# A message-passing kernel on one core: edge units multiplied and summed in rounds of three instead of two

## The edit

`RUNS` cuts the 16 units of an iteration into rounds of 3, 3, 2, 3, 3 and 2, so a pair of graphs takes three rounds instead of four. TensorE makes all products of a round, then the small stages, then the sums of the round two before. Eight small stages now share six rounds: transposing the messages stands with transposing `r`, and the node's hidden layer with the variances, for which `r` and the variances move to columns 256 to 383 of `p`. The rings of `z` and `g` have 9 slots in place of 8. `g_done` is counted by unit instead of by two, `sum_done` by round. On ScalarE and VectorE the small stages move to other units, and some waits move ahead of them. The operations themselves, their shapes and their number stay.

```diff
@@ -22,9 +22,10 @@
 SLOT = 32
 GS = 132
-W_LAG = 4
+RUNS = ((0, 3), (3, 6), (6, 8), (8, 11), (11, 14), (14, 16))
+RUN_LAG = 2
 U_RING = 3
-Z_RING = 8
+Z_RING = 9
 X_RING = 4
 
@@ -80,9 +81,9 @@
         return self.unit(u) + 1
 
-    def batch_count(self, b):
-
-        return self.c * (UNITS // 2) + b + 1
+    def run_count(self, r):
+
+        return self.c * len(RUNS) + r + 1
 
 
@@ -463,11 +464,11 @@
                 if (k - 1).exists():
                     act.wait_ge(r_stored, (k - 1).count(16))
-                src = (p[:, 0:128] if k.c else first_r).rearrange("q (pt tq p) -> q p tq pt", pt=8, tq=4)
+                src = (p[:, 256:384] if k.c else first_r).rearrange("q (pt tq p) -> q p tq pt", pt=8, tq=4)
                 nc.scalar.copy(rT[:].rearrange("q p (tq pt) -> q p tq pt", tq=4), src).then_inc(rT_done, 1)
 
             def copy_messages(k, pair):
-                act.wait_ge(sum_done, k.batch_count(4 * pair + 3))
+                act.wait_ge(sum_done, k.run_count(3 * pair + 2))
                 if (k - 1).exists():
                     act.wait_ge(mT_full, (k - 1).count())
@@ -486,12 +487,10 @@
                                      bias=w2[:, BGN_C:BGN_C + 1], scale=w2[:, GN_C:GN_C + 1]).then_inc(g2_done, 1)
 
-            def edge_gelu(k, b):
-
-                for u in (2 * b, 2 * b + 1):
-                    act.wait_ge(z_done, k.unit_count(u))
-                    last = nc.scalar.activation(g[:, u % Z_RING, :, 0:D], z[:, u % Z_RING], ACT.Gelu)
-                last.then_inc(g_done, 1)
+            def edge_gelu(k, u):
+                act.wait_ge(z_done, k.unit_count(u))
+                slot = k.unit(u) % Z_RING
+                nc.scalar.activation(g[:, slot, :, 0:D], z[:, slot], ACT.Gelu).then_inc(g_done, 1)
 
             def lsta_constants(n):
@@ -517,24 +516,27 @@
 
             def iteration(k):
-                for b in range(UNITS // 2):
+                for u in range(UNITS):
                     if k.exists():
-                        if b == 0 and k.c == 0:
+                        if u == 0 and k.c == 0:
                             act.wait_ge(ones_done, 1)
-                        edge_gelu(k, b)
-                    if b == 0 and (k + 2).exists():
+                        edge_gelu(k, u)
+                    if u == 3 and (k + 2).exists():
                         copy_abT(k + 2)
-                    if b == 0 and (k - 1).exists():
+                    if u == 4 and (k - 1).exists():
                         copy_messages(k - 1, 1)
-                    if b == 1 and (k - 1).exists():
-                        copy_mT(k - 1)
-                    if b == 2 and (k + 1).exists():
-                        copy_rT(k + 1)
-                    if b == 4 and k.exists():
+                    if u == 5:
+                        if (k + 1).exists():
+                            act.wait_ge(rT_full, (k + 1).count())
+                        if (k - 1).exists():
+                            copy_mT(k - 1)
+                        if (k + 1).exists():
+                            copy_rT(k + 1)
+                    if u == 11 and (k + 2).exists():
+                        copy_ab(k + 2, p[:])
+                    if u == 12 and k.exists():
                         copy_messages(k, 0)
-                    if b == 5 and (k + 2).exists():
-                        copy_ab(k + 2, p[:])
-                    if b == 6 and (k - 1).exists():
+                    if u == 13 and (k - 1).exists():
                         node_gelu(k - 1)
 
@@ -554,7 +556,7 @@
                 if (k - 1).exists():
                     dve.wait_ge(s_done, (k - 1).count())
-                nc.vector.tensor_scalar(ve[:].rearrange("q a j -> q (a j)"), p[:, 0:2 * N] if k.c else first_v, 0.0, EPS,
+                nc.vector.tensor_scalar(ve[:].rearrange("q a j -> q (a j)"), p[:, 256:256 + 2 * N] if k.c else first_v, 0.0, EPS,
                                         ALU.max, ALU.add).then_inc(ve_done, 1)
 
@@ -613,7 +615,7 @@
                 s, tq = divmod(u, 4)
                 rv = rwa[k.ring(2)][:, s, TILES * tq:TILES * (tq + 1)]
-                nc.vector.tensor_tensor(z[:, u % Z_RING], up[k.unit(u) % U_RING][:],
+                nc.vector.tensor_tensor(z[:, k.unit(u) % Z_RING], up[k.unit(u) % U_RING][:],
                                         rv.unsqueeze(2).to_broadcast([128, TILES, D]), ALU.mult).then_inc(z_done, 1)
 
@@ -669,26 +671,29 @@
             def iteration(k):
                 for u in range(UNITS):
-                    if u == 10 and (k - 1).exists():
-                        dve.wait_ge(stats_done, (k - 1).count())
                     if k.exists():
                         scale(k, u)
...
                         nc.vector.tensor_copy(wc[:], p[:, 0:D])
                         nc.vector.tensor_copy(v_r[:], p[:, D:2 * D]).then_inc(fold_done, 1)
-                    if u == 0 and (k - 2).exists():
+                    if u == 1 and (k - 2).exists():
                         finish(k - 2)
-                    if u == 8 and (k - 1).exists():
-                        node_sum(k - 1)
-                    if u == 9 and (k - 1).exists():
-                        node_stats(k - 1)
-                    if u == 10 and (k - 1).exists():
-                        node_mean(k - 1)
-                    if u == 10 and (k + 2).exists():
-                        variance(k + 2)
-                    if u == 11 and (k + 2).exists():
-                        first_guess(k + 2)
+                    if u == 10:
+                        if (k + 2).exists():
+                            dve.wait_ge(v_full, (k + 2).count())
+                        if (k - 1).exists():
+                            node_sum(k - 1)
+                        if (k + 2).exists():
+                            variance(k + 2)
+                        if (k - 1).exists():
+                            node_stats(k - 1)
+                    if u == 11:
+                        if (k - 1).exists():
+                            dve.wait_ge(stats_done, (k - 1).count())
+                            node_mean(k - 1)
+                        if (k + 2).exists():
+                            first_guess(k + 2)
 
             schedule(iteration)
@@ -739,25 +744,23 @@
                 last.then_inc(u_full, 1)
 
-            def weighted_sum(k, b):
-
-                pe.wait_ge(g_done, k.batch_count(b))
-                if b == 0:
+            def weighted_sum(k, run):
+                if run == 0:
                     pe.wait_ge(wsel_done, k.count())
-                pair = b // 4
-                if b == 4:
+                if run == 3:
                     pe.wait_ge(ms_done[0], k.count())
-                elif b == 0 and (k - 1).exists():
+                elif run == 0 and (k - 1).exists():
                     pe.wait_ge(ms_done[1], (k - 1).count())
                 ws = wsel[k.ring(2)][:].rearrange("q t s -> q (t s)")
-                for u in (2 * b, 2 * b + 1):
+                for u in range(*RUNS[run]):
+                    pe.wait_ge(g_done, k.unit_count(u))
                     tq = u % 4
                     for tl0 in range(2):
...
                             at0 = SLOT * (TILES * u + tile) - 16 * tl0 - 4 * tq
                             last = nc.tensor.matmul(msg[32 * c:32 * c + 32, 0:D + 1], ws[:, at0:at0 + 32],
-                                                    g[:, u % Z_RING, tile, 0:D + 1], start=(u % 8 == 0 and tl0 == 0),
+                                                    g[:, k.unit(u) % Z_RING, tile, 0:D + 1], start=(u % 8 == 0 and tl0 == 0),
                                                     stop=(u % 8 == 7 and tl0 == 1))
                 last.then_inc(sum_done, 1)
@@ -799,29 +802,30 @@
             transpose_r(Quad(0), first_r)
             pe.wait_ge(abT_done, 2)
-            variances(Quad(1), p)
+            variances(Quad(1), p[:, 256:384])
             pe.wait_ge(gmov_const, 2)
 
...
 
                 nxt, two, prev, old = (k + 1).exists(), (k + 2).exists(), k - 1, k - 2
-                for u in range(UNITS):
-                    if k.exists():
-                        if k.unit(u) == 1:
-                            pe.wait_ge(ab_done, 2)
-                        if k.unit(u) == 2:
-                            pe.wait_ge(rT_done, 1)
-                        u_product(k, u)
-                    if u == 1 and k.c == 0:
+                for run, (first, end) in enumerate(RUNS):
+                    for u in range(first, end):
+                        if k.exists():
+                            if k.unit(u) == 1:
+                                pe.wait_ge(ab_done, 2)
+                            if k.unit(u) == 2:
+                                pe.wait_ge(rT_done, 1)
+                            u_product(k, u)
+                    if run == 0 and k.c == 0:
                         pe.wait_ge(w2_loaded, 16)
                         pe.wait_ge(fold_in, 1)
...
```

(41 more changed lines are left out.)

## What the kernel has to compute

```python
def _mlp(x, W1, b1, g, beta, W2, b2):
    h = x @ W1 + b1
    mu = jnp.mean(h, axis=-1, keepdims=True)
    var = jnp.var(h, axis=-1, keepdims=True)
    h = (h - mu) * jax.lax.rsqrt(var + LN_EPS) * g + beta
    h = jax.nn.gelu(h, approximate=False)
    return h @ W2 + b2
...
b, n, d = slots.shape
ei = jnp.broadcast_to(slots[:, :, None, :], (b, n, n, d))
ej = jnp.broadcast_to(slots[:, None, :, :], (b, n, n, d))
edge_feat = jnp.concatenate([ei, ej], axis=-1)
edge_out = _mlp(edge_feat, We1, be1, ge, bge, We2, be2)
mask = 1.0 - jnp.eye(n, dtype=slots.dtype)
w = adjacency * mask
messages = jnp.einsum('bij,bijd->bid', w, edge_out)
node_input = jnp.concatenate([slots, messages], axis=-1)
delta = _mlp(node_input, Wn1, bn1, gn, bgn, Wn2, bn2)
return slots + delta
```

## Where the time went without the edit

| what | before |
|---|---|
| measured time, median of 3 | 747.69 us |
| the profiled execution's own time | 744.66 us |
| its span | 742.4 us |
| TensorE matmul busy | 704.9 us (95%) |
| TensorE weight load busy | 551.2 us (74%) |
| VectorE busy | 674.7 us (91%) |
| ScalarE busy | 602.2 us (81%) |
| GpSimd busy | 471.9 us (64%) |
| mean granted TensorE clock | 0.985 |
| chain that ended last: TensorE's share | 88% |
| product's weight load (L737), x1024 | 180.4 us, mean 196 ns |
| scale (L616), x512 | 604.0 us, mean 1218 ns |
| GELU of the edges (L493), x512 | 527.7 us, mean 1060 ns |
| idle of ScalarE before `ms` (L474), on sums | 53.0 us |

### Its profile

The page is one execution under the profiler, slowest core; times in us unless marked ns, Lnnn a source line. Parts: engine busy times, 40 slices in busy tenths (PEclk is TensorE's granted clock), DMA queues, the critical chain, the costliest instruction groups (busy, mean ns, idle before and its releaser), DMA issues.

```text
span 742.4 us, 25734 instructions
## 1 busy us (share of the span) xinstructions
PE 704.9 (95%) x10916; PEld 551.2 (74%) x10916; DVE 674.7 (91%) x811; ACT 602.2 (81%) x774; POOL 471.9 (64%) x832
## 2 busy tenths in 40 slices
PE   4599999999999999999999999999899999999995
PEld 3477777777777777777777777777777777877773
DVE  6789999989998999899989999899899999999993
ACT  4488879878888888878978888888788988888893
POOL 5846667765667766657765666776657775666712
PEclk9599999999999999999999999999999999999998
DMA  5876766876666777676686676787666687766630
GB/s 183 182 169 152 143 162 150 179 171 151 146 152 153 175 173 164 147 156 152 160 186 159 150 157 141 161 182 173 153 135 152 150 186 170 159 147 143 153 72 15
DMA packets 176306, 114.39 MB, mean 154 GB/s; under 512 B 54848, under 2 KB 165440, under 8 KB 176192
## 3 DMA queue, kind: packets, MB, share of 16 engines
q1 hardware_dynamic: 176192, 112.75, 67.2%
HBM read 81.27 MB, written 31.46 MB: 152 GB/s over the span
## 4 chain that ended last, share of the span: by engine, by line
PE 88%; DVE 4%; DMA 3%; issue 2%; ACT 1%; SPq 0%; POOL 0%; POOLq 0%
PE up L737 37%; PE msg L759 33%; PE p L718 3%; DVE z L616 3%; PE p L700 2%; PE p L788 2%; PE p L775 2%; PE p L776 2%; PE p L701 2%; PE p L707 2%; PE p L705 2%; DMA gmov<-store_ab 1%; DMA xin<-in_xw 1%; PE p L768 1%; PE p L782 1%
## 5 line engine op out<-in xcount | busy, mean ns | idle before, releaser
L616 DVE TENSOR_TENSOR z<-up,rwa 128x1024 f32<-128x1024 f32 x512 | 604.0, 1218 | 43.1 <-PE up L737 40.7
L493 ACT ACTIVATE g<-z 128x1024 f32<-128x1024 f32 x512 | 527.7, 1060 | 61.2 <-DVE z L616 56.2
L737 PE MATMUL up<-gmov,lsta 114*128 114x512 f32 x1024 | 310.1, 424 | 17.7 <-issue 9.9
L759 PE MATMUL msg<-g,wsel 128*32 128x129 f32 x8192 | 279.0, 276 | 0.2 <-ACT g L493 0.2
L737 PEld LDWEIGHTS up<-gmov,lsta 114*128 114x128 f32 x1024 | 180.4, 196 | 89.2 <-issue 68.1
L759 PEld LDWEIGHTS msg<-g,wsel 128*32 128x32 f32 x8192 | 209.7, 109 | 46.6 <-issue 23.8
L400 POOL TENSOR_TENSOR vpe<-mv,eps 128x2 f32<-128x2 f32 x32 | 6.3, 198 | 138.9 <-DVE mv L599 138.9
L474 ACT COPY ms<-msg 128x129 f32<-128x129 f32 x64 | 17.1, 267 | 53.2 <-PE msg L759 53.0
L326 POOL CAST ab_hl<-ab 128x512 fp32r<-128x512 f32 x32 | 19.5, 611 | 58.4 <-ACT ab L460 58.4
L344 POOL TENSOR_TENSOR nt<-nt,ve 128x128 f32<-128x128 f32 x93 | 42.8, 460 | 7.3
L328 POOL TENSOR_TENSOR ab_hl<-ab,ab_hl 128x512 fp32r<-128x512 f32 x32 | 41.4, 1294 | 2.6
(11 more groups left out here) (107 smaller groups left out, 693.4 us busy)
## 6 DMA issues: line engine op xcount, KB each, us to landing
gmov<-store_ab SPq DMA_DIRECT2D x64, 512.0 KB, 5.4
xin<-in_xw SPq DMA_DIRECT2D x32, 576.0 KB, 7.0
store_ab<-ab_hl SPq DMA_DIRECT2D x32, 512.0 KB, 4.0
gmov<-store_ab SPq DMA_DIRECT2D x64, 256.0 KB, 6.0
store_s<-s_hl SPq DMA_DIRECT2D x32, 256.0 KB, 2.7
lsta<-store_s SPq DMA_DIRECT2D x128, 64.0 KB
out_x<-outs SPq DMA_DIRECT2D x32, 128.0 KB, 5.1
store_r<-rT SPq DMA_DIRECT2D x32, 64.0 KB, 1.8
```

The lines of the kernel that those rows point to most:

```text
L493: last = nc.scalar.activation(g[:, u % Z_RING, :, 0:D], z[:, u % Z_RING], ACT.Gelu)
L616: nc.vector.tensor_tensor(z[:, u % Z_RING], up[k.unit(u) % U_RING][:], rv.unsqueeze(2).to_broadcast([128, TILES, D]), ALU.mult).then_inc(z ...
L737: last = nc.tensor.matmul(up[n % U_RING][:, 4 * par:4 * par + 4, :].rearrange("q t f -> q (t f)"), selector[:, h], gmov[pair][0:K_ROWS, 2 ...
L759: last = nc.tensor.matmul(msg[32 * c:32 * c + 32, 0:D + 1], ws[:, at0:at0 + 32], g[:, u % Z_RING, tile, 0:D + 1], start=(u % 8 == 0 and tl ...
```

## Forecast, written ahead of the run

TensorE's matmuls were taken as the bound, with VectorE close behind. Savings of 26 to 36 us, limited by VectorE to 31, less 13 lost again left 18: 747.7 - 18 is about 730 us, range 717 to 746 us.

## Timing with the edit

The edit saved 1.0% of the run time.

The changed kernel takes 739.46 us (median of 6 runs, 738.38 to 739.79) beside 745.71 us for the kernel before (6 runs, 743.32 to 749.47). The ratio is 0.990, with a 95% interval of 0.9876 to 0.9925. The profiled execution took 739.79 us with a span of 737.6 us, 4.8 us under the span before. The forecast was 730 us, counted from a median of 747.69 us over three runs; the six runs put the kernel before 2 us lower.

What follows compares the result with a forecast made beforehand.

Steps and rivals of the forecast that it cites:

- TensorE sets the time: TensorE's matmuls bound the kernel: busy for 95% of the span, 88% of the chain of waits, 21.74 us per iteration.
- Two rounds fewer save 0.8 to 1.1 us per iteration: On TensorE, switching between sums and products costs 0.40 to 0.57 us a round; dropping two saves 26 to 36 us.
- 0.4 us per iteration is lost again, in part to TensorE waiting for the messages' copy: Longer rounds with three product buffers leave VectorE dry and TensorE waiting for the copy at times, losing 13 us in all.
- VectorE limits past 31 us: VectorE waits for products only 0.96 us per iteration, so it becomes the bound once 31 us in all are saved.
- VectorE runs dry where the hidden layer and the variances share a round: In that round VectorE was expected to run out of products most, as part of the 0.4 us lost per iteration.
- The margin to the other side: Copies behind a 1.06 us GELU stall TensorE in two rounds, losing 2.0 us against 1.1 gained: near 765 us; slower 0.14.

## Afterwards

### Why the prediction was wrong in size, and right in direction by luck

**The main cause of the measured 6 us.** The change did not make the usual iteration faster (21.73 us before, 21.75 after). It made the long ones rare. Before, in nine of 28 steady iterations (one quad of four graphs each) TensorE stood at the first product of a quad, 9.0 us in all, because the DMA loads of its operands were issued late, in eight of the nine behind a load that waits for the store of `r` to land. After, two such stops were left in the whole run, 0.53 and 0.35 us, and only the second lies in these 28 iterations. By the traces the 28 iterations take 8.4 us less; the start is 2.5 us and the end 1.0 us longer, which makes the span of the profiled executions 4.8 us shorter, where the medians of all runs lie 6.3 us apart. Issuing the load of `r` behind those loads, in the kernel before and with nothing else changed, took it from 745.3 to 734.4 us, more than the whole change gives. The same line in the changed kernel gave 738.0 beside 739.5 us, so the change had already taken that gain. With the late loads gone from both kernels, the changed one was the slower, by 738.0 to 734.4 us.

**The step that failed.** The prediction summed 31 us saved by fewer switches less 13 us lost again to VectorE and the messages' copy, 18 us net. The runs showed 0.70 us saved and 0.69 us lost again in each iteration, nothing net, so both terms were mis-sized; and the 6 us that were measured came from a term that the sum did not have, the late loads. That the direction came out right is therefore luck. The loads stood in its material: it had 68.1 us of idle time of the products' weight loads in 248 pauses, the longest 8.0 us. Pauses of 0.20 us each would make 49.6 us and the wait at the start 8.0 us, so some 10 us were something else, and the prediction read them as switching.

**"TensorE sets the time": right.** In the changed kernel a wait of TensorE in each iteration costs its full length: with 0.47 us of it removed in each iteration the kernel took 725.8 us in place of 739.5, 13.7 us less.

**"Two rounds fewer save 0.8 to 1.1 us per iteration": over-sized.** By the blocks of four against six products and 32 against 48 sums, a round costs 0.12 + 0.14 = 0.26 us beyond its work, so two cost 0.52 us; doing the small stages side by side gave another 0.18 us. The prediction had 0.40 to 0.57 us for a round. It added up the idle time of the weight loads (0.20 and 0.17 us) and the first load (196 ns). The trace shows no idle time of the matmuls at the same places, and their starts (1.04 us for four products and 1.50 for six, 1.02 us for 32 sums and 1.46 for 48) leave only the 0.12 and 0.14 us: most of a pause of the weight loads costs the matmuls nothing. The Trainium skill, page "TensorEngine Tiling (Array Packing)", section "Key Properties", says that a change of tiling mode drains TensorE; the block costs of 0.12 and 0.14 us at the switches between 128-column and 32-column work allow a small cost of that kind, without showing that a drain is what makes it.

**"0.4 us per iteration is lost again, in part to TensorE waiting for the messages' copy": right in kind, too small.** It was 0.69 us, practically all of the 0.70 saved. The copy of the messages stood behind a GELU of 1.07 us on ScalarE, and the transposes waited 0.47 us for it; moved ahead of that GELU the kernel took 725.8 us. The third product of a round waited 0.22 us for a buffer that VectorE freed late, since it made the output sum (0.34 us) first; with that sum one unit later as well the kernel took 722.2 us, and the usual period was 21.05 us, 0.69 us under the 21.74 us of the kernel before. So a saving of the kind that was forecast is real, at 0.7 us for 0.8 to 1.1, and the change as made hands it back.

**"VectorE limits past 31 us" (0.96 us of idle time in each iteration): not reached.** With both waits gone VectorE still waited for products, 1.6 us in an iteration (0.43 + 0.40 + 0.78), and its busy share was 91%.

**"VectorE runs dry where the hidden layer and the variances share a round": wrong in effect.** It does run dry there, for 0.39 us (and for 1.05 us a round earlier, behind the transposes that waited for `ms`), but TensorE is the limit, so this idle time costs nothing.

**The margin to the other side.** Waits of about 1 us in two rounds of each iteration were named as the way to 765 us. The waits came in two rounds, as 0.47 and 0.22 us. By the forecast's own 2.0 us lost and 1.1 us gained in each iteration, 29 us in all, that case would have ended near 777 us; the 12 us taken off for overlap were not worked out.

What stays open: why the store of `r` took over 3 us to land in nine of the 28 iterations of the kernel before (eight with a stop and one without) and 1.8 us in most others, and at most 2.9 us after the change. The nine come every third or fourth iteration, which no run explains. The earlier issue of the store (0.77 us, by the node output, of which the product's earlier start uses 0.5) is in the traces; what shortened its landing was not isolated, so how the change made the stops rare is shown only in part. The start, 2.5 us longer, holds 1.6 us of waits of products for VectorE that the start before did not have, and was not tested either. Nor was the changed kernel run with both waits removed and the load of `r` issued last.

### What to carry to other kernels

When a pipelined kernel's mean period is above its usual one, look at the long iterations first: here nine scattered stops, named only "issue", held more than the whole change won, and moving one load back in the DMA queue removed them. When work is packed into fewer, longer rounds, look at every copy that a neighbouring engine makes between two rounds: it must not stand behind a long instruction, or the saved switches are paid back as waits. The cost of switching between two kinds of matmul is read from blocks of different length (four against six products, 32 against 48 sums), not by adding up idle times of the weight loads.

### What the runs showed of the hardware

The store of 64 KB to DRAM, up to the issue of a load that waits for it, took 1.8 us in most iterations and 3.2 to 3.7 us in nine of the kernel before, among other traffic. The Trainium skill, page "DMA: Bandwidth & Descriptors", section "Anatomy of one DMA — SWDGE (gpsimd) path", puts the fixed part of a DMA issued by GpSimd at about 2.0 us. The store here is issued by SyncE, so its 1.8 us is near that figure without testing it.

A product matmul (114 rows, 512 columns) followed others of its kind at 0.23 us each (0.46 us for two), and one of the sums at 27 ns (0.44 us for 16), while the profile gives means of 422 and 275 ns for one. The profile's lengths are longer than the distance from start to start, so they overlap, and only starts can be summed.
